# Choosing the rows of three batches inside the last steps of the first stage

### What is the reference?

```python
x = x + jnp.tanh(g_xattn[0]) * xattn(_layernorm(x), ctx_2048)       # both factors quantised, einsum 'emk,enk->emn'
x = x + jnp.tanh(g_ffn[0]) * ffn(_layernorm(x), ...)

def ffn(hidden_states, ...):
    k = max(1, int(T * CAPACITY))                                    # 128
    scores = jnp.einsum('btd,d->bt', hidden_states, w_router)
    _, idx = jax.lax.top_k(scores, k)
    idx = jnp.sort(idx, axis=-1)
    sel, sel_scores = hidden_states[b, idx], scores[b, idx]
    h = _rms_norm(sel.reshape(S, D), ln1_w)                          # S = 4 * 128
    ...                                                              # q, k, v with rotation by idx, causal attention, wo
    ...                                                              # rms norm, silu(gate) * up, down
    gated = gate * processed + (1.0 - gate) * sel
    return hidden_states.at[b, idx].set(gated)
```

### What was edited?

Buffers and constants of the choice, and the staging buffers of the weight stream, get the memory of the first stage's weight buffer of batches 0 and 2, which is free after step 23. Loads and constants are issued in step 25, the splitting of the facts of the first 24 tiles into three bf16 pieces goes from VectorE in the second stage to GpSimd in step 26. Marking, placing and locating the rows of batches 0, 1 and 2 go into steps 28 to 32, and the rank units of the last steps become 5 in step 30, 4 in step 31 and none in step 32. The rounding of the first weight block goes from the second stage to the end of step 31. The second stage keeps the last batch's choice, all gathers, the normalising and the transposes; the inverse root mean square is computed there for the found rows only, on GpSimd.

```diff
+def late_buffers(nc, ctx, g):
...
+        g.weights = WeightStream(nc, st, ctx, D // P, 2 * P)
...
+        kept = bytes_left(nc)
+        c.ones = sb("ones_c", [P, T // 2], BF16)
...
+def set_consts(pool, nc, g):
...
+def split_facts(pool, g, part, tiles):
...
+    pieces = [c.facts[:, 2 + n * N_FACTS:2 + (n + 1) * N_FACTS, tiles] for n in range(3)]
+    rest = g.token_facts
+    for n in range(2):
+        pool.tensor_copy(pieces[n], rest[:, :, tiles]).then_inc(S["pieces_ready"], 1)
+        pool.wait_ge(S["pieces_ready"], part * 5 + 2 * n + 1)
+        pool.tensor_tensor(c.rest[n][:, :, tiles], rest[:, :, tiles], pieces[n], ALU.subtract).then_inc(S["pieces_ready"], 1)
+        pool.wait_ge(S["pieces_ready"], part * 5 + 2 * n + 2)
+        rest = c.rest[n]
+    pool.tensor_copy(pieces[2], rest[:, :, tiles]).then_inc(S["pieces_ready"], 1)
+
...
+def mark_chosen(dve, g, b):
+    c, S = g.choose, g.choose.S
+    dve.tensor_reduce(c.rank[:, b, :], g.ranks[:, b, :, :], AX, ALU.add).then_inc(S["ranked"], 1)
+    dve.wait_ge(S["ranked"], b + 1)
+    dve.tensor_scalar(c.chosen[:, b, :], c.rank[:, b, :], float(K_SEL), None, ALU.is_lt).then_inc(S["chosen"], 1)
+
+def make_one_hot(dve, g, b, ps_place):
+    c, S = g.choose, g.choose.S
+    NT = g.NT
+    dve.wait_ge(S["placed"], b + 1)
+    dve.scalar_tensor_tensor(c.place_at[:, b, :], ps_place[:, :NT], 1.0, c.chosen[:, b, :], ALU.add, ALU.mult).then_inc(S["place_at"], 1)
+    dve.wait_ge(S["place_at"], b + 1)
+    if b >= 2:
+        dve.wait_ge(S["located"], b - 1)
+    dve.tensor_tensor(c.one_hot[b % 2][:, :, :], c.place[:, :].unsqueeze(1).broadcast_to([P, NT, K_SEL]),
+                      c.place_at[:, b, :].unsqueeze(2).broadcast_to([P, NT, K_SEL]), ALU.is_equal).then_inc(S["hot"], 1)
+
+def read_found(dve, g, b, ps_facts):
+    c, S = g.choose, g.choose.S
+    here = slice(b, b + 1)
+    dve.wait_ge(S["located"], b + 1)
+    dve.tensor_reduce(c.pos[:, here], ps_facts[:, 0:2], AX, ALU.add).then_inc(S["pos_found"], 1)
+    dve.tensor_reduce(c.found[:, b, :], ps_facts[:, 2:FACTS].rearrange("p (i n) -> p n i", i=3), AX, ALU.add).then_inc(S["row_found"], 1)
+    dve.wait_ge(S["pos_found"], b + 1)
+    dve.tensor_tensor(g.idx[:, here], c.pos[:, here], c.batch_first[:, here], ALU.add).then_inc(S["idx_found"], 1)
+
+def place_rows(pe, g, b, ps_place):
+    c, S = g.choose, g.choose.S
+    NT = g.NT
+    pe.wait_ge(S["consts"], CONSTS)
+    pe.wait_ge(S["chosen"], b + 1)
+    if b:
+        pe.wait_ge(S["place_at"], b)
+    pe.matmul(ps_place[:, :NT], c.after[:, :], c.chosen[:, b, :], start=True, stop=False)
+    for t in range(NT - 1):
+        last = pe.matmul(ps_place[:, t + 1:NT], c.ones[:, :P], c.chosen[:, b, t:t + 1].broadcast_to([P, NT - 1 - t]),
+                         start=False, stop=t == NT - 2)
+    last.then_inc(S["placed"], 1)
+
+def locate_rows(pe, g, b, ps_facts, ready):
+    c, S = g.choose, g.choose.S
+    NT = g.NT
+    pe.wait_ge(S["pieces_ready"], ready)
+    pe.wait_ge(S["hot"], b + 1)
+    if b:
+        pe.wait_ge(S["row_found"], b)
+    for t in range(NT):
+        last = pe.matmul(ps_facts[:, 0:FACTS], c.one_hot[b % 2][:, t, :], c.facts[:, :, b * NT + t], start=t == 0, stop=t == NT - 1)
+    last.then_inc(S["located"], 1)
...
+        CHOSEN_IN = {TILES - 4: 0, TILES - 2: 1, TILES - 1: 2}
...
-            return range((r - RANKING - 1) * PER_STEP, (r - RANKING) * PER_STEP) if RANKING < r <= TILES else ()
+            if r == TILES - 2:
+                return range(15, 20)
+            if r == TILES - 1:
+                return range(20, 24)
+            return range((r - RANKING - 1) * PER_STEP, (r - RANKING) * PER_STEP) if RANKING < r < TILES else ()
...
+                def load_late():
+                    c = g.choose
+                    sp.wait_ge(S["products"], RANKING)
+                    for m in range(2):
+                        g.weights.load(sp, m, m, qkv_block(g, 0, m))
+                    sp.dma_start(c.ln1[:, :], g.ln1_w.unsqueeze(0).broadcast_to([P, D])).then_inc(c.S["consts_in"], 16)
+                    sp.dma_start(g.freq_col[:, :], g.freq.unsqueeze(1)).then_inc(c.S["consts_in"], 16)
...
+                    if r == RANKING + 1:
+                        load_late()
...
+                    if r == RANKING + 1:
+                        pool.wait_ge(S["products"], RANKING)
+                        set_consts(pool, nc, g)
+                    if r == RANKING + 2:
+                        pool.wait_ge(S["batch_scored"], RANKED)
+                        split_facts(pool, g, 0, slice(0, RANKING))
+                    if r == TILES - 1:
+                        g.weights.round_lo(pool, 0, 0)
...
+                    if r == TILES - 4:
+                        dve.wait_ge(S["counted"], NT)
+                        mark_chosen(dve, g, 0)
+                    if r == TILES - 2:
+                        make_one_hot(dve, g, 0, ps_place)
                     rank(ranked_in(r)[:2])
+                    if r == TILES - 1:
+                        read_found(dve, g, 0, ps_facts)
+                        make_one_hot(dve, g, 1, ps_place)
+                    if r == TILES:
+                        make_one_hot(dve, g, 2, ps_place)
+                        read_found(dve, g, 1, ps_facts)
...
+                        if r == TILES:
+                            read_found(dve, g, 2, ps_facts)
+                        dve.tensor_tensor(g.token_facts[:, SCORE, batch], g.token_facts[:, SCORE, batch], g.token_facts[:, RSTD, batch], ALU.mult).then_inc(S["batch_scored"], 1)
+                    if r > TILES - 4 and r in CHOSEN_IN:
+                        dve.wait_ge(S["counted"], (CHOSEN_IN[r] + 1) * NT)
+                        mark_chosen(dve, g, CHOSEN_IN[r])
...
-                    tally(ranked_in(r - 1)[2:])
+                    if r < TILES - 1:
+                        tally(ranked_in(r - 1)[2:])
...
+                    if r >= TILES - 2:
+                        tally(ranked_in(r)[2:])
+                    if r == TILES - 1:
+                        g.weights.round_hi(act, 0, 0)
...
+                        if b == B - 1:
+                            pe.wait_ge(g.choose.S["row_found"], RANKED)
...
+                        if r == TILES:
+                            place_rows(pe, g, 2, ps_place)
+                            locate_rows(pe, g, 2, ps_facts, 5)
...
+                                    if r == TILES - 3:
+                                        pe.wait_ge(S["w_hi_ready"], TILES)
+                                        pe.wait_ge(S["w_lo_ready"], TILES)
+                                        place_rows(pe, g, 0, ps_place)
+                                    if r == TILES - 1:
+                                        pe.wait_ge(S["row_copied"], 2 * RANKED)
+                                        locate_rows(pe, g, 0, ps_facts, 5)
+                                if n == 14 and r == TILES - 1:
+                                    place_rows(pe, g, 1, ps_place)
+                                if n == 42 and r == TILES - 1:
+                                    locate_rows(pe, g, 1, ps_facts, 5)
...
-                for m in range(2):
-                    g.weights.load(sp, m, m, qkv_block(g, 0, m))
...
                 for b in range(LAST):
                     gather(b)
+                invert(0, slice(0, LAST))
+                split_facts(pool, g, 1, slice(LAST * NT, B * NT))
                 gather(LAST)
-                g.weights.round_lo(pool, 0, 0)
+                invert(1, slice(LAST, B))
...
-                g.weights.round_hi(act, 0, 0)
...
+                for t in range(NT):
+                    if t >= 2:
+                        dve.wait_ge(S["counted"], t - 1)
+                    compare(dve, g, LAST, t, score_row, above[t % 2], tie[t % 2][:, :]).then_inc(S["compared"], 1)
+                centre(0)
                 dve.wait_ge(S["counted"], NT)
-                choose(LAST, B)
+                mark_chosen(dve, g, LAST)
+                make_one_hot(dve, g, LAST, ps_place)
+                centre(1)
+                read_found(dve, g, LAST, ps_facts)
                 for b in range(LAST - 1):
                     keep(b)
...
-                find(0, LAST)
...
+                place_rows(pe, g, LAST, ps_place)
+                locate_rows(pe, g, LAST, ps_facts, 10)
...
+        k_hi, k_lo, v_hi = g.in_hole
+        v_lo = [sb(f"v_lo{i}", [P, S_ALL], F32R) for i in range(2)]
```

More of the change, by code:

```diff
@@ L49, in compare @@
 def compare(dve, g, b, c, score_row, above, tie):
-    own = g.scores[:, b * g.NT + c:b * g.NT + c + 1]
+    own = g.token_facts[:, SCORE, b * g.NT + c:b * g.NT + c + 1]
     at = c * P
@@ L67, in keep_clocked, with bytes_left, sem, sb @@
         pe.matmul(out, left, right, start=True, stop=True)
-NEG_MEAN, SQUARES, RSTD = range(3)
+NEG_MEAN, SQUARES, RSTD, SCORE = range(4)
+N_FACTS = 4
+FACTS = 2 + 3 * N_FACTS
+def bytes_left(nc):
+    return nc.sbuf_bytes_remaining
+def late_buffers(nc, ctx, g):
+    B, T, D = g.x.shape
```

(189 more changed lines are left out.)

55 lines of the change are left out of this document (20 added, 35 removed).

### Where does the old version spend its time?

One profiled execution on the slowest core, in us unless ns is written; L12 is line 12 of the kernel. 1 busy time (PEld: TensorE's weight loads), 2 busy tenths in 40 slices (PEclk: granted clock), 3 DMA queues, 4 the chain that ended last, 5 costly groups with the idle time before them and its releaser, 6 DMA issues. The chain is left out here.

```text
span 1495.7 us, 19427 instructions
## 1 busy us (share of the span) xinstructions
PE 1348.0 (90%) x6486; PEld 1103.0 (74%) x6487; DVE 960.8 (64%) x1410; ACT 720.3 (48%) x1370; POOL 650.3 (43%) x436
## 2 busy tenths in 40 slices
PE   1299999999998169999999899999999999999997
PEld 0288777778776147777777788888888888888886
DVE  7989999999787677777777524265563256145312
ACT  4889999999677444444444332242322122122210
POOL 3457777776543322222222344344443434344442
PEclk9999999999999589999999999999999999999999
DMA  5667676765432422222222063333333343333331
GB/s 197 211 197 250 234 247 241 247 218 182 155 127 99 141 71 57 57 57 57 56 56 56 19 193 99 85 85 98 99 90 107 84 112 84 104 93 96 101 84 57
DMA packets 179711, 183.28 MB, mean 123 GB/s; under 512 B 6040, under 2 KB 153536, under 8 KB 179648
## 3 DMA queue, kind: packets, MB, share of 16 engines
q1 hardware_dynamic: 177344, 174.11, 37.6%
q0 software_dynamic: 2304, 8.39, 1.6%
HBM read 146.82 MB, written 35.65 MB: 122 GB/s over the span
## 5 line engine op out<-in xcount | busy, mean ns | idle before, releaser
L638 POOL TENSOR_TENSOR w_rest<-w_staged,w_top 128x2048 fp32r<-128x2048 f32 x72 | 331.8, 4609 | 582.1 <-ACT w_top L634 582.1
L634 ACT ACTIVATE w_top<-w_staged 128x2048 fp32r<-128x2048 f32 x72 | 137.8, 1913 | 232.8 <-PE ps_d L1538 124.0
L602 PE MATMUL ps_o<-w_hi,a_hi 128*128 128x512 f32 x512 | 203.9, 398 | 3.4 <-issue 3.0
L602 PE MATMUL ps_o<-w_hi,a_lo 128*128 128x512 f32 x512 | 204.0, 398 | 0.0
L602 PE MATMUL ps_o<-w_lo,a_hi 128*128 128x512 f32 x512 | 200.7, 392 | 0.0
L1511 DVE TENSOR_TENSOR o_lo<-act_t,o_hi 128x512 f32 x32 | 142.8, 4462 | 36.3 <-ACT o_hi L1455 36.3
L602 PEld LDWEIGHTS ps_o<-w_hi,a_hi 128*128 128x128 f32 x512 | 96.7, 189 | 25.2 <-issue 6.9
L1198 PE MATMUL ps_proj<-h_hi,w_top 128*128 128x512 f32 x256 | 107.2, 419 | 6.5 <-DVE w_rot L1120 5.8
L602 PEld LDWEIGHTS ps_o<-w_hi,a_lo 128*128 128x128 f32 x512 | 96.4, 188 | 20.1
L602 PEld LDWEIGHTS ps_o<-w_lo,a_hi 128*128 128x128 f32 x512 | 96.7, 189 | 19.0
L1518 DVE TENSOR_TENSOR x_t<-x_t,ps_d 128x512 f32 x32 | 22.0, 687 | 133.3 <-PE ps_d L1538 133.3
(11 more groups left out here) (288 smaller groups left out, 3097.2 us busy)
## 6 DMA issues: line engine op xcount, KB each, us to landing
x_ring<-in_x_dram SPq DMA_DIRECT2D x32, 512.0 KB, 5.6
x_ahead<-in_x_dram SPq DMA_DIRECT2D x32, 512.0 KB, 3.3
hidden_dram<-x SPq DMA_DIRECT2D x32, 512.0 KB, 4.3
out_dram<-x SPq DMA_DIRECT2D x32, 512.0 KB, 3.8
w_staged<-in_L_ffn_w_gate_dram SPq DMA_DIRECT2D x32, 512.0 KB, 4.3
w_staged<-in_L_ffn_w_up_dram SPq DMA_DIRECT2D x32, 512.0 KB, 5.5
w_staged<-in_L_ffn_w_down_dram SPq DMA_DIRECT2D x32, 512.0 KB, 4.5
c_ahead<-in_ctx_dram SPq DMA_DIRECT2D x26, 512.0 KB, 5.5
```

The lines of the kernel that those rows point to most:

```text
L602: last = pe.matmul(ps_o[i][:, cols], left[i][:, k, :], right[w][:, k, cols], start=n % (3 * KB) == 0, stop=n % (3 * KB) == 3 * KB - 1)
L634: act.activation(self.hi[slot][:, :, :], self.staged[slot][:, :, :], ACT.Copy).then_inc(self.hi_ready, 1)
L638: pool.tensor_tensor(self.lo[slot][:, :, :], self.staged[slot][:, :, :], self.hi[slot][:, :, :].bitcast(F32), ALU.subtract).then_inc(self. ...
```

### How fast was the old version?

| | before |
|---|---|
| median of 3 runs | 1498.57 us (1498.27 to 1499.91) |
| the profiled execution: its time, its span in the trace | 1497.43 us, 1495.7 us |
| busy over the span: TensorE, VectorE, ScalarE, GpSimd | 90%, 64%, 48%, 43% |
| window 452 to 468 us: TensorE, VectorE, ScalarE, GpSimd busy; clock | 13.06, 12.78, 11.23, 6.85 us; 1.00 |
| window 468 to 484 us | 15.88, 11.36, 13.10, 5.80 us; 1.00 |
| window 484 to 500 us | 2.20, 8.85, 9.94, 7.95 us; 0.61 |
| window 500 to 516 us | 3.18, 12.07, 3.37, 6.81 us; 0.50 |
| window 516 to 532 us | 6.08, 10.48, 9.29, 5.45 us; 0.61 |

### Faster or slower?

New time over old: 1.0098, so slower.

| | before | after |
|---|---|---|
| median of 5 runs each | 1499.91 us (1498.27 to 1499.99) | 1515.00 us (1509.43 to 1517.33) |
| ratio of the runs | | 1.0098, 95% interval 1.0074 to 1.0122 |
| the profiled execution: its time, its span | 1497.43 us, 1495.7 us | 1511.56 us, 1509.8 us |

The account below looks back on a forecast made before the run. The prediction saw no engine full where the change acts: the second stage is a chain of short operations, with TensorE mostly waiting. Its terms, -18 + 11 + 1, about -6 us, gave 1492 us, range 1485 to 1499.

Parts of the forecast that it names:

- The second stage's gain: Second stage, last batch's scores to first projection, lasting 47.6 us: the chain of short operations loses 18 us.
- Eight rank units run back to back: Second stage, last batch: eight units counted some 11 us after its start instead of 24.8, taking 13.8 us off.
- What lies behind the ranks: Second stage: first weights' rounding leaves, with it the stretched 3.60 us centring; shorter gather waits too; about 4.5 us more gain.
- The last steps' cost: End of the first stage, steps 30 and 31 crowded: last scores about 11 us later than 489.71.
- 8 us of new work on VectorE: Steps 30 and 31: three more rank units, two one-hot matrices and small companions, about 8 us.
- a stop of 4 us: Step 31: TensorE stops at the fifteenth product until batch 1 is marked, an estimated 4 us.
- a rounding of 4.6 us: End of first stage: GpSimd's 4.6 us rounding stands ahead of the last tile's mean, needed for square sum and score.
- 2.47 us to spare: End of first stage: VectorE's slack ahead of the last products, only 2.47 us before the change.
- The term of 1 us for the rest of the first stage: Steps 25 and 26: GpSimd's new work adds 1 us.
- the strongest way to a slower kernel: Crowded last steps and rounding delay the scores by 21 us, giving 1502 us; chance of slower 0.13.

### Why was the prediction wrong?

The forecast was 1492 us, a gain of 6; the measured median is 1515 us. Up to the first projection the forecast came within 3 us of the trace, in part because two misses offset each other; it missed what the change did to the stages behind.

**The main cause of the measured outcome is the place of two buffers.** The change gives the weights' and the rows' buffers new addresses. Their distance in a partition was a multiple of 256 bytes and is now 192 bytes off one, and from the first projection on each 128x512 fp32r matmul of the weight stream (a stationary block of weights, with the chosen rows streamed past it) starts 233.3 ns after the one before instead of 226.7. The 2688 such matmuls behind attention give 2688 x 6.67 ns = 17.9 us, and the trace shows 17.0 us between the first output product and the end (655.6 us against 638.6). Moving the rows by 192 bytes in the unchanged kernel (1498.61 us beside it), with nothing else, made it 1515.86 us; moving them by 320 more in the changed kernel, which makes the distance a multiple of 256 again, made that 1496.25 us; moving weights and rows together by 192 in the unchanged kernel left it at 1498.31 us. The prediction had no term for this, and here it failed most: it summed waits and operations of the stages that the diff names, and took the durations of all others as given; those behind attention grew by 17.0 us.

**The second stage's gain, forecast as 18 us, came out a little larger, by the steps named:** 47.6 us from its start to the first projection became 26.7. Eight rank units run back to back, and ranks are ready after 10.8 us, as against the 11 forecast and 24.8 before. What lies behind the ranks gave 6.9 us where 4.5 were forecast. The centring that had taken 3.60 us, from 529.43, takes 1.28 now that GpSimd's rounding of weights is elsewhere; in the kernel before it ran beside that rounding:

```profile
527.43 4.52 POOL L638 TENSOR_TENSOR w_rest<-w_staged,w_top 128x2048 fp32r<-128x2048 f32 x1 [1.60 <-ACT w_top L634]
```

**The last steps' cost, forecast as 11 us, came out at that size:** from VectorE's operation on x tile 29 to the last scores it went from 23.4 to 34.5 us. The events are those named, but that the number fits so well is in part luck: the costs listed for it (8 us of new work on VectorE, a stop of 4 us, a rounding of 4.6 us, less 2.47 us to spare) were not added up to 11. In the trace VectorE came 4.3 us later from x tile 29 to x tile 30, as with two more rank units ahead of it the marking of batch 1 lies at 486.84, just before x tile 30. TensorE stopped 3.55 us for that mark, at the fifteenth product of step 31 (4 forecast):

```profile
487.12 0.17 PE L199 MATMUL ps_c<-chosen,after 128*128 128x8 bf16 x1 [3.55 <-issue]
```

Behind the stop the granted clock was 0.50 from 488.2 to 491.2 us, the lower of its two levels, and products started 427 ns apart instead of 227, a cost that the forecast did not have; from x tile 30 to x tile 31 it took 2.1 us more. The last 4.7 us came from GpSimd's rounding, 498.93 to 504.35, which stood ahead of the last tile's mean; the mean's reader on ScalarE waited 5.68 us for it. While the rounding ran, VectorE's addition of one column, 0.16 us elsewhere, took 4.27 us and ended at 504.37 with it. By the Trainium skill (SBUF — State Buffer, SBUF: two separate sides) a VectorE operation with two inputs in SBUF and a GpSimd operation that reads SBUF share a pair of ports under an exclusive lock, held for a whole instruction; the trace agrees, with 4.27 us for this addition, whose two inputs are in SBUF. It cost the end little here, as the score had to wait for the mean anyway.

**The term of 1 us for the rest of the first stage was the step that failed in the sum:** it was put down to GpSimd's new work in steps 25 and 26 and is 7.7 us, from another cause. GpSimd's five operations of splitting took 1.8 us, in time in which it had nothing else to do. But the ten loads that the change issues in step 25 went out one after the other from 415.36 to 424.05 in the queue that also issues x tiles; the next x tile's load was issued at 424.69, ScalarE waited 7.36 us for it, and TensorE stood for 6.82 us. With the ten loads issued in step 28, behind the last x tile, steps 25 to 29 took 66.79 us against 66.46 before the change, and the loss was gone. The prediction had no term for what stands behind these loads in the queue. The median of that kernel (1510.68 us) is not clear of the changed kernel's 1515.00 by their intervals; the traces are.

**The sum as it came out:** -21.1 us from the last scores to the first projection, +11.1 in the last steps and +7.7 in steps 25 to 29 are -2.3 us; with -0.7 in the steps before them that is -3.0 us at the first projection; then +0.2 in attention and +17.0 behind it. The forecast saw the strongest way to a slower kernel in crowded last steps, which would have delayed the scores by 21 us; they came 18 us later in all and were still paid for. The loss came from stages that the prediction did not look at. With the distance back at a multiple of 256 bytes, the change is worth 2.4 us in the medians (0.9985, interval 0.9975 to 0.9995): a gain clear of noise, under 0.2%, with the 7.7 us of steps 25 to 29 still lost in it.

**What stays open:** the mechanism inside the chip that makes the distance count. The runs show that it depends on the distance of the moving from the stationary operand and not on either address, with 0 and 256 bytes free and 32, 64, 128 and 192 not. By the Trainium skill (TensorE: Matmul & The Clock Gate, Step-by-step: what each phase is for) TensorE reads its moving operand and its weights over two independent read ports; spacings of 226.7 and 233.3 ns, set by the distance of these two operands, are not what reads without any bearing on each other would give, and the measurement decides; that the two reads hinder each other is a guess from this, and no run shows how. Attention has 768 slower matmuls of its own (5.1 us by the same product). In the changed kernel's trace it hid them, 314.8 us against 314.6; with the rows alone moved it took 317.2 us, and with the ten loads put off to step 28 317.3. Which waits took them up was not followed. Why the changed kernel's runs spread over 7.9 us, and those of the kernel before over 1.7, is not explained either.

### What carries over to other kernels?

When a change moves buffers, work out the addresses of the two operands of every long matmul stream, and for fp32r products of 128x512, as here, keep their distance a multiple of 256 bytes (other types and shapes were not measured); a few words of unused memory decided over 1% of this kernel. After a change compare the spacing of matmuls in stages that it does not touch before looking for its cost in those that it does. A load that is moved earlier stands in a queue: ask what is issued behind it, and put it behind the last load that something waits for.

### What did the runs show of the hardware that was not expected?

- The spacing of back-to-back 128x512 fp32r matmuls, each with its own block of weights, at a granted clock of 1.00 depends on the distance between the moving and the stationary operand in a partition: 226.7 ns at a remainder of 0 and 256 bytes (modulo 512), 228.8 at 64, 232.4 at 128, 233.3 at 32 and 192.
- Ten loads issued in a row took SyncE's queue 8.7 us, from 415.36 to 424.05, the large ones up to 1.8 us each.
